# Eight-core graph-network stack: state halves turned by DMA, weight scale from a bound, L0 bias on TensorE

## The chip, the cores and the metric

The kernel runs as one program on the 8 cores of one Trainium2 chip. Each core takes 16 of the 128 graphs and works alone. The metric is the device time of the slowest core, in microseconds. Two timed runs of the kernel before gave 185.69 and 186.63 us, median 186.16 us.

## The reference, cut to what matters

Every graph has 128 nodes with 128 features (`x`) and a 128x128 adjacency `adj`. Four layers follow, each on `relu(layernorm(x))` and each added to `x`:

```
L0:  h = relu(concat(x, (adj / rowsum) @ x) @ W + bias)
L1:  A = (adj != 0);  h = x;  five times:
       m = h @ weight[l];  agg = A^T @ m
       r = sigmoid(agg Wir + h Whr + b);  z = sigmoid(agg Wiz + h Whz + b)
       n = tanh(agg Win + bi + r * (h Whn + bh));  h = (1 - z) * n + z * h
L2:  softplus(xn @ W_self + (I - S adj S) xn @ W_neigh)
L3:  relu(((1 + eps) x + adj @ x) @ W1 + b1) @ W2 + b2
```

`L0 bias` is not zero, and neither are the other biases.

## The kernel before

**Tiling.** A core's 16 graphs are four groups of four, so a group is a tile of 128x512. L1 is 20 *steps*: one group in one of the five layers. `STEP_GROUP` fixes their order as groups 0 1 0 2 1 0 3 2 1 0 3 2 1 0 3 2 1 3 2 3, steps 0 to 19. Up to four groups are in flight, and what is left of L0 and the first parts of L2 and L3 run between the steps. Each engine's program is a hand-written order of small functions, called one after the other at the end of its block. Engines wait on each other through semaphores, and a waiting instruction holds up all that stands behind it on its engine. `BANK_OF` says which of the eight PSUM banks a use takes; `take` makes TensorE (PE) wait until the bank's last reader is done.

**Numbers in halves.** L1 keeps its state transposed, features on the partitions and nodes along a row, and splits every operand into two float16 halves, high and low. One product of operands is then three float16 matmuls (`gate`, L826 to L828).

**One step of L1.** `aggregate(k)` (L849, L850) multiplies the state, nodes on the partitions, by the pattern of the adjacency: eight matmuls into `ps_Q`. ScalarE (ACT) rounds the result to `agg_hi` (L666), VectorE (DVE) makes `agg_lo` (L435). `message_r/z/n` and `state_r/z/h` are three matmuls of 128x512 each. ACT takes the two sigmoids (L671, L677) and the tanh (L684); DVE runs `reset`, `candidate`, `take_new` and `update` (L441, L448, L454, L460); GpSimd (POOL) makes `kept` (L280).

**The turn between two layers.** `update` leaves the new float32 state. Two things are made of it for the group's next step. For the state products ACT rounds it to `state_hi` (L662) and POOL subtracts to get `state_lo` (L275). For `aggregate` the nodes must be on the partitions: PE transposes the float32 state in four pieces into `ps_T` (`transposes`, L762), ACT rounds that to `node_hi` (L652), DVE subtracts to get `node_lo` (L429). In the first layer of a group `node_hi` and `node_lo` come from `rows` instead and the turn goes the other way.

**Weights.** The message weights are folded with the input weights, `msgT[l] @ ihT`, one float32 product for each layer (`fold`, L784). Before, ACT copies each from PSUM into the SBUF tile `wide` (`copy_fold`, L626), beside the loaded `hhT`; DVE takes the largest magnitude of each of the six (L382, with L387 for `hhT`), then of the six (L393). PE turns that column into a row, DVE takes its maximum (L398), PE spreads it over the partitions, and DVE derives the scale `wscale` and what depends on it (`scales`, L402 to L414). Then each of the six weight blocks is split into `w_hi` (ACT, L631) and `w_lo` (DVE, L423). Steps cannot start their gate matmuls ahead of the first split.

**L0.** `l0_turn`, `l0_products`, `l0_owns` and `l0_sum` on PE, copies on ACT, then `add_bias` on POOL (L269), and `gather` on DVE (L365), which waits for the sum and for the bias. Ahead of all of it PE runs 124 filler matmuls (`warm`, L773) and waits for the fold's weights, since `fold(0)` stands ahead of `l0_turn(0)` in PE's order.

**DMA.** SyncE (SP) issues all loads at the start, and the five stores at the end, each behind a wait for its piece.

Of the kernel before, what the change touches and what calls it, by code (L numbers as in the profile page):

```python
# [12 lines left out]
P = 128  # L13
CORES = 8
GRAPHS = 128 // CORES
GB = 4
# [30 lines left out]
BANK_OF = dict(l0_turn="X J X I".split(),  # L47
               l0_products="J I J X".split(),
               l0_owns="I J X I".split(),
               l0_sum="X I J X".split(),  # L50
               message_n="J I X J I X J I X J I X J I X I I J X T".split(),
               out_turn="J I I I".split(),
               lap_turn="J X J X".split(),
               l2_turn="J I Z J T".split(),
               l2_products="J J H Z H".split(),
               l2_sum="T R T I T".split(),
               mix="J H X J T".split(),
               hide0="R R H Z H".split(),
               hide1="Z J Z X R".split(),
               project="I R I J I".split())  # L60
# [46 lines left out]
def gnn_stack_kernel(nc, c):  # L107
    R_, Z_, N_ = range(GATES)
    with ExitStack() as ctx:
# [25 lines left out]
        wide = sb("wide", [P, LAYERS + 1, GATES * P])  # L135
# [3 lines left out]
        ext, top, wscale = sb("ext", [P, LAYERS + 2]), sb("top", [P, 4]), sb("wscale", [P, 1])  # L139
        peak = sb("peak", [1, 1])  # L140
# [8 lines left out]
        fold_bank = [psT, psQ, psR, psZ, psT]  # L149
        ps_row, ps_peak = psR[0:1, 0:P], psR[:, P:P + 1]  # L150
        bank_of = {use: [bank[n] for n in names] for use, names in BANK_OF.items()}

        class Norm:
# [11 lines left out]

        x_loaded, adj_loaded, adjT_loaded = (
# [5 lines left out]
        (folded, copied, fold_extremes, hh_extreme, extreme, row_made, peak_made, spread, scale_link, scales_ready,  # L172
         w_hi_done, w_lo_done) = sems(
            "folded copied fold_extremes hh_extreme extreme row_made peak_made spread scale_link scales_ready w_hi_done "
# [3 lines left out]
         l0_neigh_done, l0_own_done, l0_biased, l0_summed, l0_gathered, x1_done) = sems(  # L178
            "pattern_done row_summed row_safe row_inv_done l0_turned l0_rowsT_done l0_neigh_made l0_own_made "
            "l0_neigh_done l0_own_done l0_biased l0_summed l0_gathered x1_done")  # L180
# [23 lines left out]
        def _(sp):  # L204
# [8 lines left out]

            load_x(0)
# [5 lines left out]
            sp.dma_start(wide[:, LAYERS, :], c["hhT_in"]).then_inc(hh_loaded, 16)  # L220
# [16 lines left out]
        def _(pool):  # L237
# [67 lines left out]

            identity(); root0(0); root0(1); add_bias(0); root0(2); root1(0); add_bias(1); root0(3); add_bias(2)
            state_low(0); root1(1); state_low(1); keep(0); root1(2); add_bias(3); state_low(2); state_low(3); root1(3)
            keep(1); keep(2); state_low(4); keep(3); state_low(5); state_low(6); keep(4); state_low(7); state_low(8)
            keep(5); root_of_sums(0); keep(6); state_low(9); state_low(10); add_loops(0); keep(7); root_of_sums(1); keep(8)
# [7 lines left out]
        def _(dve):  # L317
# [717 lines left out]
```

## Time and profile before

| | us |
|---|---|
| median of the runs shown | 186.16 (185.69 to 186.63) |
| the profiled execution, its own time | 185.37 |
| span of its slowest core, core 7 | 183.1 |
| spans of the eight cores | 180.6 to 183.1 |
| PE busy | 171.4 (94%) |
| DVE busy | 155.2 (85%) |
| ACT busy | 136.5 (75%) |
| POOL busy | 95.9 (52%) |

The span runs from the first to the last instruction of the core; 2.3 us of the execution's own time lie around it. A busy PE is a union of pipelined matmuls whose ends are modelled: each 128x512 matmul is drawn 0.38 us long and the next starts 0.215 us after it. So gaps of PE below some 0.2 us do not show. DVE instructions are drawn with a short overlap in the same way.

### The profile page before, as it was taken

How to read it: one execution, taken by the hardware profiler on the slowest of the kernel's cores; microseconds unless marked ns; L12 is line 12 of the kernel's file. 1: busy time of each engine (PE TensorE's matmuls, PEld its weight loads, DVE VectorE, ACT ScalarE, POOL GpSimd, SP SyncE). 2: the span in 40 equal slices, each digit the busy share in tenths (PEclk: the TensorE clock that was granted, in tenths of full speed). 3: DMA queues.
4: the chain of work that ended last, by engine and by line, in shares of the span. 5: the costliest groups of instructions: out<-in, count | busy, mean ns of one | idle time of the engine just before them, and what ended most of it. 6: DMA issues, size and time to landing. Idle time of an engine off the chain costs nothing.

```text
span 183.1 us, 3732 instructions; the slowest of 8 cores (180.6 to 183.1 us)
## 1 busy us (share of the span) xinstructions
PE 171.4 (94%) x1290; PEld 118.5 (65%) x1290; DVE 155.2 (85%) x450; ACT 136.5 (75%) x250; POOL 95.9 (52%) x103
## 2 busy tenths in 40 slices
PE   7949999998999999799999989999989999999994
PEld 7937899853545655355565546554458689887793
DVE  0357999999999999978997999999999999993942
ACT  2033989897988988496867967758769979898850
POOL 1012556339284485659984758735728273535510
PEclk9987999999999999999999999999999999999999
DMA  5899400000000000000000000000000000001022
GB/s 75 160 298 281 183 4 0 2 4 0 0 0 0 5 0 0 0 4 0 2 0 4 0 0 2 4 0 0 2 4 0 0 5 0 0 4 57 0 102 70
DMA packets 3185, 5.81 MB, mean 32 GB/s; under 512 B 480, under 2 KB 992, under 8 KB 3168
## 3 DMA queue, kind: packets, MB, share of 16 engines
q1 hardware_dynamic: 3168, 5.59, 10.9%
q8 instruction: 10, 0.16, 0.4%
q14 instruction: 7, 0.06, 0.1%
HBM read 4.54 MB, written 1.05 MB: 30 GB/s over the span
## 4 chain that ended last, share of the span: by engine, by line
PE 40%; DVE 35%; ACT 10%; issue 6%; DMA 6%; SPq 1%; DVEq 0%
DMA fold_pack<-fold_in 6%; DVE rgate L441 3%; PE ps_T L762 3%; DVE norm_stats L320 3%; DVE node_lo L429 3%; PE ps_I L964 3%; DVE agg_lo L435 2%; DVE own L365 2%; PE ps_R L828 2%; PE ps_R L826 2%; PE ps_R L827 2%; DVE state L460 2%; PE ps_Z L826 2%; PE ps_Z L828 2%; PE ps_Z L827 2%
## 5 line engine op out<-in xcount | busy, mean ns | idle before, releaser
L275 POOL TENSOR_TENSOR state_lo<-state,state_hi 128x512 f16<-128x512 f32 x20 | 23.6, 1184 | 32.9 <-ACT state_hi L662 21.6
L280 POOL TENSOR_TENSOR kept<-zgate,state 128x512 f32<-128x512 f32 x20 | 25.3, 1270 | 11.4 <-ACT zgate L677 11.3
L249 POOL TENSOR_TENSOR norm_rstd<-norm_var,minus_half 128x4 f32<-128x4 f32 (+1 forms) x18 | 17.0, 945 | 24.7 <-DVE norm_var L332 22.2
L608 ACT ACTIVATE rows<-x,norm_shift,norm_rstd 128x128 f32<-128x128 f32 x48 | 19.8, 483 | 9.4 <-POOL norm_shift L252 9.4
L671 ACT ACTIVATE rgate<-ps_R,brz,gscale 128x512 f32<-128x512 f32 x20 | 15.5, 776 | 6.6 <-PE ps_R L828 6.6
L320 DVE BATCH_NORM_STATS2 norm_stats<-x 128x6 f32<-128x128 f32 x64 | 14.0, 278 | 6.7 <-DMA x<-x_in 6.5
L677 ACT ACTIVATE zgate<-ps_Z,brz,gscale 128x512 f32<-128x512 f32 x20 | 15.6, 778 | 2.6 <-PE ps_Z L828 2.4
L666 ACT ACTIVATE agg_hi<-ps_Q 128x512 f16<-128x512 f32 x20 | 11.9, 596 | 6.0 <-PE ps_Q L850 5.9
L441 DVE SCALAR_TENSOR_TENSOR rgate<-ps_H,bhn,rgate 128x512 f32<-128x512 f32 x20 | 14.9, 745 | 1.6 <-ACT rgate L671 1.4
L773 PE MATMUL ps_H<-filler 128*128 128x128 f16 x196 | 14.2, 240 | 1.1 <-DVE filler L336 1.1
L435 DVE TENSOR_TENSOR agg_lo<-ps_Q,agg_hi 128x512 f16<-128x512 f32 x20 | 13.7, 684 | 1.0 <-ACT agg_hi L666 0.5
L773 PEld LDWEIGHTS ps_H<-filler 128*128 128x128 f16 x196 | 13.6, 110 | 1.1 <-DVE filler L336 1.1
L429 DVE TENSOR_TENSOR node_lo<-ps_T,node_hi 128x512 f16<-128x512 f32 x16 | 10.9, 683 | 2.2 <-ACT node_hi L652 2.2
L849 PE MATMUL ps_Q<-pattern,node_hi 128*128 128x128 f16 x80 | 11.1, 219 | 1.2 <-DVE agg_lo L435 1.0
L850 PE MATMUL ps_Q<-pattern,node_lo 128*128 128x128 f16 x80 | 11.1, 219 | 0.0
L762 PE MATMUL ps_T<-ident,state 128*128 128x128 f32 x64 | 9.8, 276 | 0.9 <-DVE state L460 0.8
L849 PEld LDWEIGHTS ps_Q<-pattern,node_hi 128*128 128x128 f16 x80 | 7.8, 98 | 4.2 <-DVE node_lo L429 2.7
L652 ACT ACTIVATE node_hi<-ps_T 128x512 f16<-128x512 f32 x16 | 9.6, 597 | 1.1 <-PE ps_T L762 0.8
L662 ACT ACTIVATE state_hi<-state 128x512 f16<-128x512 f32 x16 | 10.0, 629 | 0.3 <-DVE state L460 0.2
L762 PEld LDWEIGHTS ps_T<-ident,state 128*128 128x128 f32 x64 | 7.4, 141 | 3.6 <-DVE state L460 2.0
L850 PEld LDWEIGHTS ps_Q<-pattern,node_lo 128*128 128x128 f16 x80 | 7.8, 98 | 1.3
L826 PE MATMUL ps_H<-state_hi,w_hi 128*128 128x512 f16 x20 | 7.6, 379 | 1.0 <-DVE rgate L441 0.9
(273 smaller groups left out, 516.2 us busy)
## 6 DMA issues: line engine op xcount, KB each, us to landing
x<-x_in SPq DMA_DIRECT2D x4, 256.0 KB, 7.4
adjT<-adjT_in SPq DMA_DIRECT2D x4, 256.0 KB, 7.7
adj<-adj_in SPq DMA_DIRECT2D x4, 256.0 KB, 8.1
out<-hid SPq DMA_DIRECT2D x3, 256.0 KB, 2.5
fold_pack<-fold_in SPq DMA_DIRECT2D x1, 512.0 KB, 10.1
late_pack<-late_in SPq DMA_DIRECT2D x1, 448.0 KB, 8.6
out<-hid SPq DMA_DIRECT2D x2, 128.0 KB, 1.9
l_pack<-l_in SPq DMA_DIRECT2D x1, 192.0 KB, 9.1
```

The costliest lines, as they stand in the source:

```text
L249: nc.gpsimd.tensor_tensor(at(n.rstd, part), at(n.var, part), at(minus_half, part), ALU.pow)\
L275: nc.gpsimd.tensor_tensor(state_lo[g][:], state[g][:], state_hi[g][:], ALU.subtract).then_inc(state_ready, 1)
L280: nc.gpsimd.tensor_tensor(kept[g][:], zgate[g][:], state[g][:], ALU.mult).then_inc(kept_done, 1)
L320: last = nc.vector.bn_stats(n.stats[:, b, :], of(x, b))
L429: nc.vector.tensor_tensor(node_lo[g][:], across(rows, GROUPS[g]) if STEP_LAYER[k] == 0 else psT[:], node_hi[g][:], ALU.subtract).then_inc( ...
L435: nc.vector.tensor_tensor(agg_lo[g][:], psQ[:], agg_hi[g][:], ALU.subtract).then_inc(agg_split, 1)
L441: nc.vector.scalar_tensor_tensor(r[:], psH[:], bhn[:], r[:], ALU.add, ALU.mult).then_inc(reset_done, 1)
L608: last = nc.scalar.activation(of(rows, b), of(x, b), ACT.Relu, bias=n.shift[:, b:b + 1], scale=n.rstd[:, b:b + 1])
L762: last = nc.tensor.transpose(seat(ps, b), of(tile, b), ident[:])
L773: nc.tensor.matmul(psH[:, 0:P], filler[:], filler[:], start=True, stop=True)
L849: nc.tensor.matmul(psQ[:, here], node_hi[g][:, here], of(pattern, graph), start=True, stop=False)
L850: last = nc.tensor.matmul(psQ[:, here], node_lo[g][:, here], of(pattern, graph), start=False, stop=True)
```

## The change

- **Turn by DMA.** For steps of layers 1 to 4 `node_hi` and `node_lo` are no longer made from a PE transpose. SP issues two transposing DMAs for each such step, one that turns `state_hi` into `node_hi` and one that turns `state_lo` into `node_lo` (128 KB each, 32 in all). The first waits for `state_hi`, the second for `state_lo`; `aggregate` waits for both to land. `transposes`, `node_high` and `node_low` remain for the four first-layer steps alone.
- **Scale from a bound.** DVE takes the largest magnitude of `ihT`, of `msgT` and of `hhT` right from the loads. PE turns the three columns into a row, DVE reduces it to three values, and forms the larger of 128 x first x second and third. `copy_fold` is gone, the tile `wide` is gone, and `w_hi` and `w_lo` of a folded weight are split straight from the PSUM bank in which PE left it, which is held until then.
- **L0 bias on PE.** `l0_owns` first puts the bias into each graph's seat with a one-row float32 matmul and then accumulates on it. POOL's `add_bias` is gone.
- **New orders** on PE, DVE, ACT and POOL, new banks and new counts of fillers. `fold(0)` now stands behind `l0_sum(0)`, and `fold(2)`, `fold(3)` and `fold(4)` stand between the first steps.

```diff
+            def turn_high(k):
+                g = STEP_GROUP[k]
+                sp.wait_ge(state_hi_done, k + 1)
+                sp.dma_start_transpose(graphs(node_hi[g][:]), state_hi[g][:]).then_inc(hi_turned[g], 16)
+
+            def turn_low(k):
+                g = STEP_GROUP[k]
+                sp.wait_ge(state_ready, k + 1)
+                sp.dma_start_transpose(graphs(node_lo[g][:]), state_lo[g][:]).then_inc(lo_turned[g], 16)
...
+            turn_high(2); turn_low(2); turn_high(4); turn_low(4); turn_high(5); turn_low(5); turn_high(7); turn_low(7)
+            turn_high(8); turn_low(8); turn_high(9); turn_low(9); turn_high(10); turn_low(10); turn_high(11); turn_low(11)
+            turn_low(12); turn_high(12); turn_low(13); turn_high(13); turn_high(14); turn_low(14); turn_high(15)
+            turn_low(15); turn_high(16); turn_low(16); turn_high(17); turn_low(17); turn_high(18); turn_low(18)
+            turn_high(19); turn_low(19)
...
-            def add_bias(g):
-                pool.wait_ge(l0_own_done, g + 1)
-                nc.gpsimd.tensor_tensor(graphs(across(own, GROUPS[g])), graphs(across(own, GROUPS[g])),
-                                        l0_bias.to_broadcast([P, GB, P]), ALU.add).then_inc(l0_biased, 1)
...
+            keep(13); state_low(16); keep(14); state_low(17); keep(15); state_low(18); keep(16); root2(0); keep(17)
+            add_loops(0); scale_adj(2); scale_adj(3); state_low(19); keep(18); root2(1); add_loops(1); add_loops(2)
...
-            def extreme_of_fold(l):
-                dve.wait_ge(copied, l + 1)
-                nc.vector.tensor_reduce(ext[:, l:l + 1], wide[:, l, :], AX, ALU.max, apply_absolute_value=True)\
-                  .then_inc(fold_extremes, 1)
+            def extreme_of_fold():
+
+                dve.wait_ge(fold_loaded, 16)
+                nc.vector.tensor_reduce(ext[:, 0:1], ihT, AX, ALU.max, apply_absolute_value=True)
+                nc.vector.tensor_reduce(ext[:, 1:2], fold_pack[:, GATES * P:], AX, ALU.max, apply_absolute_value=True)\
+                  .then_inc(fold_extreme, 1)
...
             def peak_of_row():
+
                 dve.wait_ge(row_made, 1)
-                nc.vector.tensor_reduce(peak[:], ps_row, AX, ALU.max).then_inc(peak_made, 1)
+                nc.vector.tensor_reduce(peak[:], ps_row.rearrange("o (t p) -> o t p", p=P), AX, ALU.max).then_inc(row_peaks, 1)
+                dve.wait_ge(row_peaks, 1)
+                nc.vector.scalar_tensor_tensor(bound[:], peak[:, 0:1], float(P), peak[:, 1:2], ALU.mult, ALU.mult)\
+                  .then_inc(fold_bound, 1)
+                dve.wait_ge(fold_bound, 1)
+                nc.vector.tensor_tensor(bound[:], bound[:], peak[:, 2:3], ALU.max).then_inc(peak_made, 1)
...
+            constants(); statistics0(0); column_sums(0); sum_rows(0); nonzero(0); extreme_of_fold(); statistics0(1)
+            gather(0); statistics0(2); close0(0); statistics1(0); extreme_of_hh(); sum_rows(1); sum_rows(2); peak_of_row()
+            nonzero(1); node_low(0); scales(); statistics0(3); split_low(0); gather(1); split_low(1); close0(1)
...
+            update(16); aggregate_low(18); take_new(17); leave(1); update(17); statistics2(1); reset(18); clip(1)
+            candidate(18); statistics_of_rows(1); take_new(18); update(18); add_relu(0); leave(2); aggregate_low(19)
...
-            def copy_fold(l):
-                act.wait_ge(folded, l + 1)
-                nc.scalar.activation(wide[:, l, :], fold_bank[l][:, 0:GATES * P], ACT.Copy).then_inc(copied, 1)
...
             def aggregate(k):
                 g = STEP_GROUP[k]
                 if STEP_LAYER[k] == 0:
+                    pe.wait_ge(node_ready, g + 1)
+                    pe.wait_ge(pattern_done, g + 1)
                 else:
+                    pe.wait_ge(hi_turned[g], 16 * STEP_LAYER[k])
+                    pe.wait_ge(lo_turned[g], 16 * STEP_LAYER[k])
                 take(psQ, agg_split, k + 1)
...
-            warm(124); fold(0); l0_turn(0); fold(1); l0_products(0); l0_owns(0); fold(2); fold(3); l0_sum(0); fold(4)
+            warm("T", 148); l0_turn(0); warm("Q", 12); l0_products(0); l0_owns(0); l0_sum(0); fold(0); warm("R", 38)
+            l0_turn(1); fold(1); l0_products(1); row_of_extremes(); l0_owns(1); l0_turn(2); transposes(0); spread_peak()
+            warm("Q", 7); l0_products(2); aggregate(0); l0_sum(1); l0_owns(2); state_z(0); state_r(0); state_h(0)
+            message_r(0); l0_turn(3); message_z(0); l0_sum(2); message_n(0); fold(2); l0_products(3); transposes(1); fold(3)
+            l0_owns(3); aggregate(1); l0_sum(3); fold(4); state_r(1); state_h(1); message_r(1); state_z(1); aggregate(2)
```

## Rows read from the trace of the kernel before

**Rows 1.** Windows, core 7: stretch, length, busy time of each engine, clock, DMA.

```profile
12.75:28.00 15.25, 15.23 (x116) 12.90 (x117) 13.26 (x58) 10.89 (x25) 6.91 (x9) 0.89 0.50 155
28.00:76.30 48.30, 45.07 (x322) 27.37 (x321) 46.79 (x116) 40.94 (x76) 28.05 (x27) 1.00 0.00 1
76.30:99.90 23.60, 23.60 (x148) 13.08 (x146) 19.65 (x31) 18.41 (x30) 16.27 (x13) 1.00 0.01 2
99.90:151.00 51.10, 49.07 (x349) 30.82 (x348) 49.53 (x139) 40.21 (x66) 31.21 (x30) 1.00 0.01 1
151.00:183.10 32.10, 29.11 (x243) 25.19 (x240) 22.19 (x92) 23.14 (x51) 11.54 (x19) 1.00 0.09 33
```

**Rows 2.** The page's chain that ended last, share of the span by engine.

```profile
PE 40%; DVE 35%; ACT 10%; issue 6%; DMA 6%; SPq 1%; DVEq 0%
```

**Rows 3.** Groups by form, core 7: count, busy us, mean ns of one, idle before.

```profile
L429 DVE TENSOR_TENSOR node_lo<-ps_T,node_hi 128x512 f16<-128x512 f32 x16 | 10.9, 683 | 2.2 <-ACT node_hi L652 2.2
L762 PE MATMUL ps_T<-ident,state 128*128 128x128 f32 x64 | 9.8, 276 | 0.9 <-DVE state L460 0.8
L652 ACT ACTIVATE node_hi<-ps_T 128x512 f16<-128x512 f32 x16 | 9.6, 597 | 1.1 <-PE ps_T L762 0.8
L662 ACT ACTIVATE state_hi<-state 128x512 f16<-128x512 f32 x16 | 10.0, 629 | 0.3 <-DVE state L460 0.2
L275 POOL TENSOR_TENSOR state_lo<-state,state_hi 128x512 f16<-128x512 f32 x20 | 23.6, 1184 | 32.9 <-ACT state_hi L662 21.6 <-ACT state_hi L659 11.2
L382 DVE TENSOR_REDUCE ext<-wide 128x1 f32<-128x384 f32 x5 | 2.7, 547 | 0.9 <-ACT wide L626 0.9
L269 POOL TENSOR_TENSOR own<-own,l_pack 128x512 f32<-128x512 f32 x4 | 5.5, 1372 | 2.5 <-ACT own L643 2.5
```

**Rows 4.** Chain of waits by time: start, length, what; one node_lo, four transposes.

```profile
30.60 0.60 DVE node_lo L429
...
110.40 0.44 PE ps_T L762 x4
```

**Rows 5.** Timeline, start of the kernel: start us, us, engine, operation.

```profile
1.06 9.32 PE L773 MATMUL ps_H<-filler 128*128 128x128 f16 x124 [1.06 <-DVE filler L336]
...
12.75 1.65 PE L784 MATMUL ps_T<-fold_pack 128*128 128x384 f32 x2 [2.37 <-DMA fold_pack<-fold_in]
...
20.34 1.13 DVE L365 SCALAR_TENSOR_TENSOR own<-ps_X,row_inv,own 128x128 f32<-128x128 f32 x4
...
33.35 0.21 DVE L414 TENSOR_SCALAR bhn<-column_pack,wscale 128x1 f32<-128x1 f32 x1
```

**Rows 6.** Windows in the load phase, columns as in the first group.

```profile
11.00:12.00 1.00, 0.00 (x0) 0.00 (x0) 0.60 (x1) 0.83 (x3) 0.00 (x0) 1.00 0.99 333
...
13.00:14.00 1.00, 1.00 (x2) 0.48 (x3) 0.60 (x4) 0.00 (x0) 0.00 (x0) 0.50 0.96 247
```

**Rows 7.** DMA issues (KB each, median us to landing) and SP's longest issue.

```profile
out<-hid SPq DMA_DIRECT2D x2, 128.0 KB, 1.9
x<-x_in SPq DMA_DIRECT2D x4, 256.0 KB, 7.4
...
3.12 2.91 SPq L206 DMA_DIRECT2D x<-x_in  x1
```

**Rows 8.** Timeline, updates of steps 0, 5, 10, 17, last aggregate, update 19.

```profile
42.98 0.69 DVE L460 SCALAR_TENSOR_TENSOR state<-ps_J,kept 128x512 f32<-128x512 f32 x1
...
76.34 0.68 DVE L460 SCALAR_TENSOR_TENSOR state<-ps_X,kept 128x512 f32<-128x512 f32 x1
...
99.91 0.68 DVE L460 SCALAR_TENSOR_TENSOR state<-ps_I,kept 128x512 f32<-128x512 f32 x1
...
132.62 0.67 DVE L460 SCALAR_TENSOR_TENSOR state<-ps_J,kept 128x512 f32<-128x512 f32 x1
...
136.81 0.22 PE L850 MATMUL ps_Q<-pattern,node_lo 128*128 128x128 f16 x1
...
150.68 0.69 DVE L460 SCALAR_TENSOR_TENSOR state<-ps_T,kept 128x512 f32<-128x512 f32 x1
```

More of the change, by code:

```diff
@@ L565, in finish @@
                   .then_inc(out_done, 1)
-            constants(); statistics0(0); column_sums(0); sum_rows(0); nonzero(0); statistics0(1); extreme_of_hh()
-            extreme_of_fold(0); sum_rows(1); statistics0(2); gather(0); extreme_of_fold(1); close0(0); extreme_of_fold(2)
-            statistics1(0); extreme_of_fold(3); extreme_of_fold(4); statistics0(3); extreme_of_all(); sum_rows(2)
-            column_sums(1); gather(1); peak_of_row(); close0(1); node_low(0); statistics1(1); scales(); aggregate_low(0)
@@ L571, in _ @@
-            nonzero(1); split_low(0); nonzero(2); split_low(1); nonzero(3); sum_rows(3); gather(2); node_low(1); close0(2)
-            reset(0); candidate(0); statistics1(2); take_new(0); update(0); split_low(2); aggregate_low(1); node_low(2)
-            split_low(3); gather(3); reset(1); close0(3); aggregate_low(2); node_low(3); statistics1(3); candidate(1)
-            aggregate_low(3); reset(2); take_new(1); candidate(2); update(1); column_sums(2); take_new(2); node_low(4)
-            update(2); reset(3); aggregate_low(4); candidate(3); node_low(5); late_weights(); node_low(6); aggregate_low(5)
@@ new lines, in _ @@
+            gather(0); statistics0(2); close0(0); statistics1(0); extreme_of_hh(); sum_rows(1); sum_rows(2); peak_of_row()
+            nonzero(1); node_low(0); scales(); statistics0(3); split_low(0); gather(1); split_low(1); close0(1)
+            aggregate_low(0); statistics1(1); column_sums(1); reset(0); split_low(2); gather(2); candidate(0); close0(2)
+            node_low(1); take_new(0); nonzero(2); update(0); sum_rows(3); statistics1(2); aggregate_low(1); split_low(3)
+            gather(3); close0(3); statistics1(3); reset(1); aggregate_low(2); candidate(1); node_low(2); take_new(1)
@@ new lines, in _ @@
+            update(1); reset(2); candidate(2); aggregate_low(3); column_sums(2); take_new(2); update(2); nonzero(3)
+            reset(3); candidate(3); aggregate_low(4); split_low(4); take_new(3); node_low(3); update(3); reset(4)
+            candidate(4); aggregate_low(5); column_sums(3); take_new(4); update(4); reset(5); aggregate_low(6); safe_sums()
+            candidate(5); take_new(5); split_low(5); aggregate_low(7); reset(6); update(5); candidate(6); take_new(6)
+            update(6); reset(7); aggregate_low(8); candidate(7); late_weights(); take_new(7); aggregate_low(9); update(7)
@@ L656, in state_high @@
                 if STEP_LAYER[k] == 0:
[L657 removed]
+                    act.wait_ge(turned, g + 1)
                     nc.scalar.activation(state[g][:], psT[:], ACT.Copy)
@@ L967, in _ @@
             pe.wait_ge(filler_set, 1)
-            warm(124); fold(0); l0_turn(0); fold(1); l0_products(0); l0_owns(0); fold(2); fold(3); l0_sum(0); fold(4)
-            l0_turn(1); warm(12); l0_products(1); l0_owns(1); l0_turn(2); warm(20); l0_products(2); l0_owns(2); l0_sum(1)
-            row_of_extremes(); transposes(0); warm(24); spread_peak(); l0_turn(3); warm(8); aggregate(0); l0_products(3)
-            l0_owns(3); l0_sum(2); warm(8); state_r(0); message_r(0); state_z(0); message_z(0); transposes(1); state_h(0)
```

293 lines of the change are left out of this document (137 added, 156 removed).

## The prediction

> **What bounds the kernel now.** I first read the windows by stretch, cut at the start of the steps, at the updates of steps 5 and 10, and at the end of step 19 [rows 1]. From 28 to 76.3 us DVE is busy 46.79 of 48.30 us and from 99.9 to 151 it is busy 49.53 of 51.10: there DVE sets the pace. From 76.3 to 99.9 PE is busy 23.60 of 23.60 while DVE has 4 us of gaps: there PE does. From 151 on neither is full; that is the last group's way through L2 and L3. The chain that ended last says the same, 40% PE and 35% DVE [rows 2]. So the reader is to see two nearly full engines that take turns; work taken off one alone would be worth little beyond its own stretches. The step pace follows from the updates [rows 8]: step 0 to 5 takes 33.4 us (6.7 a step, with L0 between), 5 to 10 takes 23.6 (4.7), 17 to 19 takes 18.1.
>
> **The turns.** Taken off, for each of 16 turns: four transposes on PE, one node_hi on ACT, one node_lo on DVE [rows 3]. What they cost on a full engine is their spacing, which the chain shows: 0.60 us for a node_lo and 0.44 us for four transposes [rows 4]. By their starts five of the 16 node_lo lie between 28 and 76.3, five between 76.3 and 99.9, and six behind. Where DVE bounds: 5 x 0.60 = 3.0 and 6 x 0.60 = 3.6 us. Where PE bounds: 5 x 0.44 = 2.2 us. ACT loses 16 x 0.60 = 9.6 us; it bounds nowhere, so I count nothing.
>
> **What the turn costs instead.** Before, update to node_lo is 0.66 (transposes, as drawn) + 0.60 + 0.68 = 1.9 us. After, it is state_hi 0.63, state_lo 1.18 [rows 3] and then a DMA; the high half's DMA runs beside state_lo. The trace has no transposing DMA. Low bound of its price: 1.9 us, a plain store of the same 128 KB in a quiet queue. High bound: 7.4 us, a load of 256 KB in the crowded start [rows 7]. I take 2.5, since it is nearest to the store in bytes and in an idle queue, and add something for the turning. A turn then takes 0.63 + 1.18 + 2.5 = 4.3, which is 2.4 us more. A group's next turn comes three or four steps later, 13 us or more at the paces above, so most of it lies beside other groups' steps. Two rounds are only two steps long: 0 to 2, and 17 to 19. There I charge half of it each, 2.4 us together.
>
> **Queues passed.** SP's 32 issues stand behind the last load and ahead of the stores; an issue of a plain copy takes some 0.4 us, at worst 2.91 [rows 7], and SP has nothing else to do until the first store near 165 us. For steps 12 and 13 the low half stands ahead of the high one in SP's order, so the high one starts only once state_lo is there: 1.2 us later, with about a step of cover. `aggregate` now also depends on POOL: state_low(19) stands behind keep(17), add_loops(0) and two scale_adj, 1.3 + 2 x 1.0 us. Behind a waiting aggregate(19) on PE stand state_r(19), message_r(19) and the turns of groups 1 and 2. DVE runs some 8.5 us of other work between update(17) and aggregate_low(19); POOL 3.8, DMA 2.5 and aggregate with agg_hi 1.3 make 7.6, so it just fits.
>
> **The start.** Before, PE sits from 10.4 to 12.75 waiting for fold_pack, with its granted clock then at 0.50 [rows 5, 6], the 1.2 GHz level, and l0_turn(0) comes behind that fold at 14.2. After, 148 fillers at 9.32/124 = 0.075 us end at 12.2, `rows` are ready at 11.8, and nothing ahead of l0_turn(0) waits for fold_pack. Turn 0.7, copy 0.6, products 1.1, copy 0.6, owns beside it, sum 1.1 and semaphores bring l0_sum(0) to 17.0, so gather(0) starts 3.3 us before its 20.34 [rows 5]. DVE work in order then gives: gather, statistics0(2), close0(0), statistics1(0) until 21.9; extreme_of_hh 22.4; two sum_rows 24.6; peak 25.4; nonzero, node_low(0) 26.4; scales 27.4 against 33.56. But 5 us of these 6.2 are DVE work put off behind the scale (statistics0(3), gather(1), close0(1), statistics1(1), column_sums(1)), and DVE is the bound behind it. What counts is DVE time saved: up to 28 us DVE has 15.25 - 13.26 = 2.0 us of gaps [rows 1], of which I take 1.0. The reductions: five at a spacing of 0.50 and the small one go, 2.65 us [rows 3]; in come 384 columns (0.50), 640 (estimated 0.8 from the 384-column row), and two one-element operations with their waits, 0.4. That saves 0.95. Start together: 2.0 us.
>
> **Edits priced at nothing.** The bias: POOL loses 4 x 1.37 us [rows 3], but gather(0) waited last for the sum. PE gains 16 one-row matmuls, each between 0 and the 0.11 us of a 128x128 float32 pass, at most 1.8 us, in place of fillers. The five copies off ACT: ACT is at 10.9 of 15.25 there. Splitting from PSUM: same counts. Held banks: a bank waits for its split, which DVE runs before the bank's next gate; without that cover one step's Z or J would come some 0.6 us late. New orders: nothing by themselves.
>
> **Sum.** 3.0 + 2.2 + 3.6 + 2.0 = 10.8 saved, 2.4 given back, 0 in the last 32 us: 8.4. The profiled execution's own 185.37 becomes 177.0. The median of the runs shown stands 0.8 above that execution, so I predict 177.8 us.
>
> **Rivals.** *A, more comes off (0.10).* The earlier scale lets PE start the gates 6.2 us sooner and PE, not DVE, proves the limit; nothing of the 2.4 is seen. For: PE is at 94%. Against: DVE is full from 28 to 76.3. Then 10.8 + 4.2 = 15.0 go: 171.2.
>
> *B, the latency shows (0.20).* Group 3 is turned four times (steps 10, 14, 17, 19) and comes last. If each of its turns is exposed, 4 x 2.4 = 9.6 is given back in place of 2.4: 185.0, no change. For: the last rounds are short and POOL's queue stands in the way. Against: DVE is full of others' work while group 3 waits.
>
> *C, the DMA queue becomes the bound (0.18), slower.* Place: SP's queue. 32 transposes must pass between state_hi(2), about 38.1 us (update 0 at 42.98 less 6.2, plus 0.69 and 0.63), and the last aggregate, at 136.8 now [rows 8]. That is 98.7/32 = 3.1 us each: above this the change loses, if they do not overlap. At 4.65, the middle of my bounds, the last one lands at 38.1 + 148.8 = 186.9; the 46.3 us from the last aggregate to the end, the 2.3 around the span and the 0.8 give 236. Against: plain loads overlap in the queue and move 333 GB/s [rows 6], 0.4 us for 128 KB. For: no row shows that turned ones do.
>
> The trace has PE transposes at 0.11 us apiece in a row and no DMA transpose. The Trainium skill, VectorE: DVE Perf Modes, section The three transpose paths, gives 1309 ns for a 128x128 bf16 turn by DMA; taken four times it would make 5.2 us a DMA, and by my sum this kernel would end as in rival C. Against that, the Trainium skill, Advanced Engine Details and Errata, section X-Bar Transpose (TRN2), says turning DMAs are as fast as plain ones, which would make it the forecast. No run here shows either yet.
>
> *D, the change does not do what it says.* If fold_pack still held the start, only 1.0 us would be lost: it lies inside the forecast.
>
> **Chances.** Forecast 0.52 (its own range 174 to 181), A 0.10, B 0.20, C 0.18. The range is 170 to 190: it takes in A and B and leaves C out. A measurement of this kernel can tell 2%, 3.7 us, from no change: faster means under 182.4, slower over 189.9. Faster: 0.52 + 0.10 + 0.05 of B = 0.67. Within: 0.15 of B. Slower: 0.18.
>
> **What would show it.** Turn: the median landing of node_hi and node_lo near 2.5 us; over 3.1 with SP always issuing means C. PE: no wait at `aggregate` but at steps 2 and 19; waits on the DMAs in rounds of group 3 mean B. Start: gather(0) near 17.0 and scales ready near 27.4. Pace: steps 5 to 10 in 21.4 us instead of 23.6. End: update(19) near 142, and 32 us behind it as before. The forecast is wrong if the DMA's price is off by more than 1 us either way with its cover gone, if PE takes over as the bound in the outer stretches, or if the new orders open gaps on DVE that the old ones did not have.

## The result, and the profile after

The changed kernel takes 188.24 us (median, 187.36 to 190.96); the kernel before, on the same chips, 185.73 (184.78 to 186.63). The ratio is 1.0143, 95% interval 1.0107 to 1.0179: slower, by a little over 1%, where 177.8 us and a gain of over 4% were forecast. The time lies inside the range of 170 to 190, the sign is on the other side; of the prediction's three bands it is the middle one, "within" 2%, which had a chance of 0.15. Medians are of all executions; the ratios, here and below, leave out those in which the cores of one die ran at a lower clock and took longer.

From the page of the changed kernel (core 6): the span, TensorE's busy time, the chain that ended last by engine, and the two kinds of DMA that are new (median us from issue to landing).

```profile
span 186.4 us, 3681 instructions; the slowest of 8 cores (181.8 to 186.4 us)
PE 176.2 (95%) x1276; PEld 120.4 (65%) x1276; DVE 145.3 (78%) x432; ACT 127.8 (69%) x229; POOL 91.4 (49%) x99
PE 54%; DVE 27%; issue 6%; ACT 5%; DMA 5%; POOL 1%; SPq 1%; DVEq 0%
node_hi<-state_hi SPq DMA_TRANSPOSE x16, 2.4
node_lo<-state_lo SPq DMA_TRANSPOSE x16, 2.5
```

The work left DVE as meant (155.2 to 145.3 us) and the DMAs cost what was forecast. But PE, which was to lose 16 x 4 transposes (16 turns of four), is busy 4.8 us longer, and its share of the chain rose from 40% [rows 2] to 54%.

Windows of the changed kernel, columns as in [rows 1]: the start, the stretches between the updates of steps 5, 10 and 19, the end, and one microsecond of the start.

```profile
12.75:32.60 19.85, 19.29 (x137) 15.49 (x134) 10.97 (x50) 9.91 (x21) 5.07 (x7) 0.86 0.40 118
32.60:79.74 47.14, 46.56 (x284) 28.16 (x283) 40.63 (x109) 37.77 (x70) 23.77 (x24) 0.99 0.14 28
79.74:99.18 19.44, 19.44 (x121) 9.94 (x120) 16.87 (x31) 14.94 (x23) 15.92 (x14) 1.00 0.29 58
99.18:153.43 54.25, 50.29 (x358) 30.82 (x357) 48.70 (x141) 39.92 (x64) 34.10 (x32) 1.00 0.23 36
...
28.00:29.00 1.00, 1.00 (x5) 1.00 (x6) 0.03 (x1) 0.00 (x0) 0.00 (x0) 0.50 0.00 0
```

In the first stretch PE is busy 19.29 of 19.85 us, and DVE, full before, only 10.97. The granted clock there is 0.86 on average, and at 28 us it is 0.50, the 1.2 GHz level.

Timeline of the changed kernel, VectorE: gather(0), the end of `scales`, the updates of steps 0, 5, 10, 17 and 19.

```profile
18.81 1.13 DVE L380 SCALAR_TENSOR_TENSOR own<-ps_I,row_inv,own 128x128 f32<-128x128 f32 x4 [5.31 <-PE ps_I L770]
...
32.62 0.20 DVE L430 TENSOR_SCALAR bhn<-column_pack,wscale 128x1 f32<-128x1 f32 x1
...
46.98 0.69 DVE L474 SCALAR_TENSOR_TENSOR state<-ps_X,kept 128x512 f32<-128x512 f32 x1
...
79.74 0.68 DVE L474 SCALAR_TENSOR_TENSOR state<-ps_J,kept 128x512 f32<-128x512 f32 x1
...
99.18 0.69 DVE L474 SCALAR_TENSOR_TENSOR state<-ps_I,kept 128x512 f32<-128x512 f32 x1
...
133.89 0.68 DVE L474 SCALAR_TENSOR_TENSOR state<-ps_X,kept 128x512 f32<-128x512 f32 x1
...
153.43 0.69 DVE L474 SCALAR_TENSOR_TENSOR state<-ps_X,kept 128x512 f32<-128x512 f32 x1
```

Laid against the updates in [rows 8], the stretches differ by (us, after less before; the last two columns are the kernels E6, both repairs, and E8, no turns at all, from below, read in the same way):

| stretch | before | after | difference | E6 less before | E8 less before |
|---|---|---|---|---|---|
| start to update 0 | 42.98 | 46.98 | +4.00 | -3.90 | -3.60 |
| update 0 to 5 | 33.36 | 32.76 | -0.60 | -1.98 | -2.85 |
| 5 to 10 | 23.57 | 19.44 | -4.13 | -4.14 | -4.14 |
| 10 to 17 | 32.71 | 34.71 | +2.00 | -0.24 | -0.31 |
| 17 to 19 | 18.06 | 19.54 | +1.48 | +1.47 | +1.45 |
| 19 to the end | 32.42 | 32.97 | +0.55 | +0.49 | +0.55 |
| span | 183.1 | 186.4 | +3.30 | -8.30 | -8.90 |

So the change gained most between updates 5 and 10, and lost that again at the start, between 10 and 17, and from 17 on. The chain that ended last shows the first two losses (start us, length, what):

```profile
14.44 0.41 PE ps_J L827 x2
14.85 0.42 PE ps_J L828 x2
...
27.17 0.72 PE ps_X L827 x2
27.90 0.72 PE ps_X L828 x2
...
100.15 1.19 SPq L227
101.39 4.30 DMA node_hi<-state_hi
105.73 0.23 PE ps_Q L860
```

L827 is the one-row bias matmul, L828 the product that accumulates on it, two instructions each. A pair takes 0.83 us; the product alone took 0.22 before, since in the chain of before eight of these instructions take 0.89. L227 is SP issuing the low turn of step 13, which waited for `state_lo`. The high half had been ready at 98.9 us, but its turn stands behind, is issued at 101.39, 2.5 us later, and lands 4.30 us after that, with `aggregate` waiting.

**Theory:** the alternation of one-row and 128-row matmuls costs some 1.5 us a group, and the slow clock behind it the rest of the start; SP's order costs the stretch 10 to 17; turns by DMA are right. **Rivals:** the turn's latency itself (B), the queue as a bound (C), the new orders or the new scale being worse than the old.

### The profile page after: what moved, and what is told of

It reads as the page before. It is cut to its first block, busy times and chain, and to the rows that moved or that the text cites. A ratio compares the mean times of both kernels' runs of the same rounds, so it can differ in the third digit from the quotient of the medians.

```text
span 186.4 us, 3681 instructions; the slowest of 8 cores (181.8 to 186.4 us)
## 1 busy us (share of the span) xinstructions
PE 176.2 (95%) x1276; PEld 120.4 (65%) x1276; DVE 145.3 (78%) x432; ACT 127.8 (69%) x229; POOL 91.4 (49%) x99
## 3 DMA queue, kind: packets, MB, share of 16 engines
HBM read 4.54 MB, written 1.05 MB: 30 GB/s over the span
## 4 chain that ended last, share of the span: by engine, by line
PE 54%; DVE 27%; issue 6%; ACT 5%; DMA 5%; POOL 1%; SPq 1%; DVEq 0%
PE ps_T L779 6%; DMA node_hi<-state_hi 5%; DVE state L474 3%; DVE norm_stats L335 3%; DVE x L482 2%; PE ps_Z L842 2%; PE ps_Z L841 2%; PE ps_Z L840 2%; PE ps_R L842 2%; PE ps_R L841 2%; PE ps_R L840 2%; PE ps_Z L770 2%; DVE rgate L455 2%; PE ps_I L770 2%; DVE rows L529 2%
## 5 line engine op out<-in xcount | busy, mean ns | idle before, releaser
L269 POOL TENSOR_TENSOR norm_rstd<-norm_var,minus_half 128x4 f32<-128x4 f32 (+1 forms) x18 | 17.6, 980 | 45.5 <-DVE norm_var L347 35.2
L860 PE MATMUL ps_Q<-pattern,node_hi 128*128 128x128 f16 x80 | 11.4, 223 | 2.7 <-DMA node_hi<-state_hi 2.1
L779 PE MATMUL ps_T<-filler 128*128 128x128 f16 x148 | 11.1, 253 | 1.1 <-DVE filler L351 1.1
L779 PEld LDWEIGHTS ps_T<-filler 128*128 128x128 f16 x148 | 10.9, 117 | 1.1 <-DVE filler L351 1.1
L840 PE MATMUL ps_R<-agg_hi,w_hi 128*128 128x512 f16 x20 | 7.6, 380 | 0.0
L840 PE MATMUL ps_Z<-state_hi,w_hi 128*128 128x512 f16 x20 | 7.6, 379 | 0.0
L841 PE MATMUL ps_Z<-state_lo,w_hi 128*128 128x512 f16 x20 | 7.6, 379 | 0.0
L842 PE MATMUL ps_Z<-state_hi,w_lo 128*128 128x512 f16 x20 | 7.6, 379 | 0.0
```

The costliest lines, as they stand in the source:

```text
L269: nc.gpsimd.tensor_tensor(at(n.rstd, part), at(n.var, part), at(minus_half, part), ALU.pow)\
L779: nc.tensor.matmul(ps[:, 0:P], filler[:], filler[:], start=True, stop=True)
L840: nc.tensor.matmul(ps[:], w_hi[:, layer, w_at], hi, start=start, stop=False)
L860: nc.tensor.matmul(psQ[:, here], node_hi[g][:, here], of(pattern, graph), start=True, stop=False)
```

## The experiments

All times are medians on the same chip as runs of the kernel before, and each ratio is to those.

**E1, the bias on POOL again.** In the changed kernel the one-row matmuls go, `add_bias` comes back on POOL and `gather` waits for it.

```diff
-                    nc.tensor.matmul(seat(ps, b), ones_row[:], l0_bias[0:1, 0], start=True, stop=False)
-                    last = nc.tensor.matmul(seat(ps, b), of(rowsT, b), l0_w[:, 0, :], start=False, stop=True)
+                per_graph(ps, rowsT, lambda b: l0_w[:, 0, :], GROUPS[g]).then_inc(l0_own_made, 1)
...
+            identity(); root0(0); root0(1); add_bias(0); root0(2); root1(0); state_low(0); add_bias(1); root0(3)
```

> The changed kernel with the L0 bias put on by POOL again, as before; all else as changed. Theory 1 (the one-row bias matmuls are what it costs): in the changed kernel a group's l0_owns takes 3.3 us on PE (eight passes of 0.41 to 0.42 us a pair) where it took 0.89, 2.4 us a group, 9.7 in all, and PE's granted clock falls to 0.50 behind the second group. So here l0_owns takes 0.89 again, scales are ready near 27, no stretch at 0.50 behind l0_owns, update(0) comes 5 to 8 us before the 46.98 of the changed kernel, and the time falls by 5 to 8 us, to 180 to 183. Theory 2 (the turns by DMA cost it): the start gains but the late steps stall as before, and under 2 us of it reach the end.

Measured: 183.46 us, ratio 0.9879 (0.9817 to 0.9941), update 0 at 42.99 us, 4.0 earlier where 5 to 8 were expected. Undoing the bias alone turns the change from a loss into a gain. It isn't the cheapest way: DVE's `gather` now waits 5.3 us for POOL, in three waits together.

**E2, the bias on PE with 128 rows.** The bias is laid out in all 128 partitions, so the identity times it gives the same sum, in as many instructions as the one-row form.

```diff
-                    nc.tensor.matmul(seat(ps, b), ones_row[:], l0_bias[0:1, 0], start=True, stop=False)
+                    nc.tensor.matmul(seat(ps, b), ident[:], l0_bias[:, 0], start=True, stop=False)
```

> The changed kernel with the same number of bias matmuls, but each with the identity as its 128-row operand and the bias on all 128 rows, in place of the one row of ones. It tells the count of matmuls from their one row. If it is the switch between one row and 128 rows: each graph's bias costs 0.22 us and l0_owns 1.8 us a group instead of 3.3, update(0) 3 to 5 us earlier, time 182 to 185. If it is the count alone: l0_owns stays at 3.3 us and the time at 188.

Measured: 180.47 us, ratio 0.9715 (0.9638 to 0.9793): 7.8 us less than the changed kernel, by one operand. Its chain, and its timeline of VectorE (gather(0), end of `scales`, update 0):

```profile
14.61 0.22 PE ps_J L827 x2
14.84 0.22 PE ps_J L828 x2
...
91.49 1.17 SPq L227
92.71 5.22 DMA node_hi<-state_hi
```

```profile
17.44 0.87 DVE L380 SCALAR_TENSOR_TENSOR own<-ps_I,row_inv,own 128x128 f32<-128x128 f32 x3 [4.13 <-PE ps_I L770]
...
27.35 0.21 DVE L430 TENSOR_SCALAR bhn<-column_pack,wscale 128x1 f32<-128x1 f32 x1
...
39.42 0.68 DVE L474 SCALAR_TENSOR_TENSOR state<-ps_X,kept 128x512 f32<-128x512 f32 x1
```

A pair takes 0.44 in place of 0.83, so a group 1.8 in place of 3.3. The scale is ready at 27.6, forecast 27.4, where it was at 32.8. The clock of this core stays at 1.00 from 22 to 36 us. Update 0 comes 7.56 us earlier. Three groups' owns lie ahead of it, 3 x 1.5 = 4.6 us, and the slow stretch of the changed kernel, from about 27.1 to 34.0 us, cost half of its 6.9 us, 3.4; together 8.0, near enough to the 7.56. The split is an estimate; no run has the one without the other.

**E3, one wide bias matmul a group.** The one-row form, but once over the 512 columns of a group, so the number of rows changes twice a group and not eight times.

```diff
-                for b in GROUPS[g]:
-                    nc.tensor.matmul(seat(ps, b), ones_row[:], l0_bias[0:1, 0], start=True, stop=False)
+                nc.tensor.matmul(ps[:].rearrange("p (b d) -> p b d", d=P), ones_row[:], l0_bias[0:1].to_broadcast([1, GB, P]), start=True, stop=False)
```

> The changed kernel with one one-row matmul of 512 columns for each group in place of four of 128: two switches between one row and 128 rows a group instead of eight. If the switches are the price (some 0.2 us each over the plain pass), l0_owns takes 2.0 to 2.3 us a group and the time is 180 to 183. If a one-row matmul costs by its columns, it stays near 3 us and the time at 185 to 188.

Measured: 182.04 us, ratio 0.9849 (0.9782 to 0.9917), and no slow clock in the start. Its chain, first group:

```profile
14.35 1.05 PE ps_J L826 x2
15.40 1.09 PE ps_J L828 x8
```

This tells the rows apart from the switching. The same eight products take 0.89 with nothing beside them, here 1.09, 0.20 more for one change from one row to 128. The wide matmul itself takes 1.05, where four times the 0.22 of E2 would be 0.88: 0.17 more for the other change. In the changed kernel a matmul takes 0.41 where 0.22 is its own time, again 0.19 for each change, eight to a group. So what costs is not that a matmul has one row, but each passage from one row count to the other. The owns of a group take 2.14 us here and 1.8 in E2, 1.0 us over three groups; by the ratios the two kernels are 2.5 apart, with intervals that overlap.
**E4, the one-row bias put into the kernel before, and E5, the 128-row form put there.** `add_bias` goes from POOL, all else stays.

```diff
-                per_graph(ps, rowsT, lambda b: l0_w[:, 0, :], GROUPS[g]).then_inc(l0_own_made, 1)
+                for b in GROUPS[g]:
+                    nc.tensor.matmul(seat(ps, b), ones_row[:], l0_bias[0:1, 0], start=True, stop=False)
+                    last = nc.tensor.matmul(seat(ps, b), of(rowsT, b), l0_w[:, 0, :], start=False, stop=True)
+                last.then_inc(l0_own_made, 1)
```

> The kernel before with only the bias moved to PE by one-row matmuls, POOL's add_bias gone, orders else as before. Theory 1: l0_owns 3.3 us a group instead of 0.89; the first groups lie on the way to gather, so slower by 3 to 7 us, 189 to 193. Theory 2 (bias is harmless): within 1 us of before.

Measured: 197.12 us, ratio 1.0636 (1.0567 to 1.0706), update 0 at 55.66 in place of 42.98, clock 0.70 on average from 30 to 40 us. That is beyond the 189 to 193 that were expected. So the loss at the start belongs to the bias and not to the new orders; in the old ones it is larger.

> The kernel before with the bias moved to PE by 128-row matmuls with the identity, in place of the one-row ones. Theory 1 (the one-row operand is what slowed the same edit to 197.1): l0_owns takes 1.8 us a group, the clock does not fall behind it, and the time is 185 to 188. Theory 2 (PE has no room for any bias matmul there): 190 or more.

Measured: 187.97 us, ratio 1.0133 (1.0091 to 1.0176), update 0 at 46.69. So 9.2 us of E4's 11.4 are the row changes and the clock. The clock of its slowest core stays at 1.00 from 20 to 50 us. What is left shows that even the cheap form is no gain where PE's order is unchanged; PE is busy 9.98 of 10.00 us from 20 to 30 there, so that it has no room for more matmuls is the likely reason.

**E6, SP's order for steps 12 and 13,** on top of E2.

```diff
-            turn_low(12); turn_high(12); turn_low(13); turn_high(13); turn_high(14); turn_low(14); turn_high(15)
+            turn_high(12); turn_low(12); turn_high(13); turn_low(13); turn_high(14); turn_low(14); turn_high(15)
```

> The changed kernel with the 128-row bias, and on SP the high halves of steps 12 and 13 turned ahead of the low ones. In the 128-row bias kernel state_hi(13) is there at 90.2 us, but its turn stands behind the low one and is issued at 92.7 as the second of four back to back, lands 5.2 us later at 97.9, and update(12) comes 9.3 us after update(11). Theory 1 (SP's order and queue stretch that turn): the high half lands near 93 and the low one near 94.5, the gap from update 11 to 12 falls by about 3 us, and since DVE has work waiting, 1 to 3 us of it reach the end: 177.5 to 179.5. Theory 2 (PE and DVE make it good later, or the next turn waits instead): within 1 us of 180.5.

Measured: 177.92 us, ratio 0.9604 (0.954 to 0.9667), 2.5 us less than E2. Update 12 follows update 11 by 5.2 us, in E2 by 9.3, and after update 5 no wait of PE for a turn is left; the one that stands ahead of it, at 56.4 us, is 0.75 us long. Not all of E2's gap was the DMA: between updates 10 and 17 the granted clock of its slowest core is 0.95 on average, in E6 1.00. Windows of E6 between updates 0, 5, 10 and 16 (cut up to 0.5 us behind them; the first begins at 28 us):

```profile
28.00:70.70 42.70, 41.95 (x272) 25.56 (x271) 39.62 (x104) 36.96 (x70) 24.19 (x25) 1.00 0.16 32
70.70:90.20 19.50, 19.50 (x122) 9.97 (x120) 16.93 (x30) 15.22 (x23) 15.96 (x13) 1.00 0.26 55
90.20:120.00 29.80, 29.79 (x181) 15.59 (x180) 26.85 (x62) 21.16 (x33) 18.08 (x17) 1.00 0.32 54
```

In these 92 us PE is short of work for 0.8, and DVE has 8.6 us of gaps: PE is now the limit there.

**E7, the same swap alone:** the edit of E6 in the changed kernel, with the one-row bias kept.

> The changed kernel with its one-row bias kept; in SyncE's order the high half of steps 12 and 13 stands ahead of the low one. If the two losses add up, it takes off what it took off beside the cheap bias, 2.5 us: about 185.7, the kernel before again. If the late start hides the transfers (everything is shifted by the same wait), nothing: 188.2.

Measured: 187.09 us, ratio 1.0052 (1.0014 to 1.009), by the ratios 0.9% or 1.7 us less than the changed kernel. Between the two expectations, nearer to adding up. The two losses are separate, and by the medians the late start hides a third of the second (1.7 of 2.5 us come off), no more than the intervals of the ratios, 0.7 us either way, allow for.

**E8, no turns at all,** on top of E2: the 32 DMAs go, and the aggregates of layers 1 to 4 wait for `state_lo` alone. This kernel leaves out the turn: these aggregates multiply the halves of the first layer.

```diff
-                    pe.wait_ge(hi_turned[g], 16 * STEP_LAYER[k])
-                    pe.wait_ge(lo_turned[g], 16 * STEP_LAYER[k])
+                    pe.wait_ge(state_ready, k + 1)
```

> The changed kernel with the 128-row bias and without any turn by DMA: aggregates of layers 1 to 4 multiply the halves left from layer 0 (this part of the computation is left out) and wait only for the low half of the state. It prices the turn's latency and the queue under the new orders. Theory 1 (turns are covered but for the stretch after step 11 and the last round): the time falls by 2 to 5 us, to 175.5 to 178.5, the most of it between updates 10 and 16 and 17 and 19. Theory 2 (the late steps are bound by DVE and PE): within 1 us of 180.5.

Measured: 175.97 us, ratio 0.9522 (0.9467 to 0.9577). Set beside E6, all 16 turns together cost 1.5 (by the ratios) to 1.9 us; the intervals of the ratios overlap, the executions themselves do not (175.87 to 176.52 and 176.57 to 177.98). The forecast charged 2.4. Rivals B (9.6) and C are out. By the table nearly all of it lies between updates 0 and 5 (0.87 us), and 0.02 between 17 and 19, where the forecast had put half of its charge. Windows from update 0 to update 17, before and in E8:

```profile
42.98:132.62 89.64, 86.15 (x533) 46.92 (x534) 83.67 (x165) 71.09 (x120) 58.92 (x51) 1.00 0.00 1
39.38:121.72 82.34, 82.34 (x509) 43.76 (x508) 74.78 (x165) 65.13 (x108) 56.38 (x49) 1.00 0.00 1
```

With the turns gone altogether no gap of PE is drawn, and DVE has 7.6 us of them. The 7.3 us saved are 3.5 of gaps on PE closed and 3.8 of its work.

**E9, the turns by DMA in the old orders.** `transposes`, `node_high` and `node_low` of layers 1 to 4 are dropped from the kernel before, `state_high` stands in the place of `node_high`, and SP turns in the order of the steps.

```diff
+            for k in range(STEPS):
+                if STEP_LAYER[k]:
+                    turn_high(k); turn_low(k)
...
-            gate_z(0); split_high(3); gate_n(0); l0_own(3); aggregate_high(1); state_high(2); node_high(2); normal1(2)
+            gate_z(0); split_high(3); gate_n(0); l0_own(3); aggregate_high(1); state_high(2); normal1(2)
```

> The kernel before with only the turns moved to DMA: the 16 later-layer transposes, node_hi and node_lo gone, state_hi put where node_hi stood in ACT's order, all other orders as before. Theory 1 (turns are fine, the bias is the cost): PE loses 7 us and DVE 9.6 us of work; faster by 2 to 8 us, 178 to 184. Theory 2 (the turn's latency and SP's issues of 1.2 us each cost what they save): same or slower, 185 to 192, with waits of aggregate on the turned halves. The orders leave less room for a turn than those of the changed kernel, so an outcome near 186 stays open between them.

Measured: 213.55 us, ratio 1.1486 (1.1398 to 1.1574), far above the 192 that was the upper end expected. Its two largest waits (total us, times, longest), and one turn from its chain:

```profile
ACT agg_hi L680 <- PE ps_Q L867: 31.9, 16, 5.4
PEld ps_Q L866 <- issue: 30.7, 13, 5.5
```

```profile
62.74 2.41 DMA node_hi<-state_hi
65.15 1.46 issue
66.61 0.26 PE ps_Q L866
```

The DMAs land as fast as in the changed kernel (2.4 and 2.5 us), so the queue isn't the bound. But PE stands at nearly every aggregate: here it came to it 3.09 us before the 66.61 at which it starts, 0.8 us after `state_hi` was made. "issue" is time for which the trace names no releaser; the low half was issued at 63.97 us, and with a landing of 2.5 it is there at 66.5, so it is the low half that PE waits for at the end. The order leaves the DMA uncovered; its price is the same as in the changed kernel.

**E10, the old orders without turns:** E9 less its 32 DMAs, with the edit of E8.

> The kernel before in its old orders, with PE's transposes, node_high and node_low left out for layers 1 to 4 and no transposing DMA in their place: the aggregates of these layers multiply the first layer's halves and wait for state_lo alone. That leaves out the turn (part of the computation). It tells what the 213.6 us of the old orders with the DMA turns are made of. If it is the landing of the DMA, some 2.4 us on each of 16 rounds behind state_lo in an order with no room for it, it comes out below the kernel before, about 176 to 180. If what costs is that aggregate now waits for state_lo at all, at a place of the old order that stood only behind node_lo, it stays above 195.

Measured: 187.92 us, ratio 1.0109 (1.0069 to 1.0149). Not the 176 to 180 of the one expectation and not the 195 of the other. The page's waits of this kernel have, among the longest:

```profile
PEld ps_Q L862 <- POOL state_lo L286: 9.2, 6, 3.4
```

So of E9's loss 25.6 us go with the DMAs, 1.6 for each of the 16 turns. Part of that is the clock behind the waits: the slowest core's mean is 0.943 in E9 and 0.982 here, which by the two levels comes to 24 and 7 us at 0.50 (an estimate), and costs up to half of the difference, 8.7 us. The 2.1 that are left, though the work of the turns is gone, fit the wait for `state_lo`, 9.2 us here, which would eat in the old order what leaving the work out should have saved. In the new orders the DMAs cost 1.5 to 1.9 us: that is what the new orders gain. Between updates 17 and 19 this kernel takes 17.99 us and behind them 32.43, as before (18.06 and 32.42); the changed kernel, E6 and E8 take 1.5 and 0.5 us more. That loss goes with the new orders, and not with the turns.

**E11, `state_low(19)` first on POOL,** on top of E6.

```diff
-            add_loops(0); scale_adj(2); scale_adj(3); state_low(19); keep(18); root2(1); add_loops(1); add_loops(2)
+            state_low(19); add_loops(0); scale_adj(2); scale_adj(3); keep(18); root2(1); add_loops(1); add_loops(2)
```

> The changed kernel with the 128-row bias and the high halves of steps 12 and 13 first (177.9 us), and on GpSimd state_low(19) ahead of add_loops(0) and the two scale_adj. If the last turn of group 3 is held by GpSimd's queue, up to its 3.3 us come off the wait for the last aggregate: 175 to 176.5. If that wait is covered by other work of VectorE, as the prediction reckoned, it stays at 177.9; if group 0's last layers are then late, it is slower by up to 1 us.

Measured: 183.46 us, ratio 0.9887 (0.9849 to 0.9924), 5.5 slower than E6, outside every expectation. Timeline of E11, first POOL, then DVE, and windows of two stretches behind them:

```profile
125.28 1.16 POOL L290 TENSOR_TENSOR state_lo<-state,state_hi 128x512 f16<-128x512 f32 x1 [3.89 <-ACT state_hi L668]
126.39 1.27 POOL L300 TENSOR_TENSOR self_adjT<-adjT,self_loop 128x512 f32<-128x512 f32 x1
127.62 2.04 POOL L312 TENSOR_TENSOR adj<-adj,sums 128x512 f32<-128x512 f32 x2
129.62 1.27 POOL L295 TENSOR_TENSOR kept<-zgate,state 128x512 f32<-128x512 f32 x1
```

```profile
125.84 3.91 DVE L529 TENSOR_SCALAR rows<-x,norm_mv 128x128 f32<-128x128 f32 x4
129.67 1.25 DVE L531 TENSOR_SCALAR l_inner<-norm_mv 128x4 f32<-128x4 f32 x1
130.83 0.69 DVE L462 TENSOR_TENSOR ps_X<-ps_X,rgate 128x512 f32<-128x512 f32 x1
```

```profile
132.00:136.00 4.00, 1.56 (x6) 1.16 (x7) 3.22 (x13) 3.94 (x7) 2.88 (x4) 0.66 0.03 6
136.00:140.00 4.00, 4.00 (x24) 3.03 (x23) 3.93 (x20) 1.44 (x4) 2.02 (x2) 0.50 0.00 0
```

And the same place in E6:

```profile
124.22 1.16 POOL L290 TENSOR_TENSOR state_lo<-state,state_hi 128x512 f16<-128x512 f32 x1 [0.65 <-ACT state_hi L668]
...
124.79 2.29 DVE L529 TENSOR_SCALAR rows<-x,norm_mv 128x128 f32<-128x128 f32 x4
```

In E6 POOL has done the other three pieces by the time `state_hi(19)` is there, and starts `state_lo` 0.65 us after its last work; the queue that the prediction worried about costs nothing. In E11 POOL idles 3.89 us and then does those pieces beside DVE's `clip(1)`. Its four instructions take 0.87 together elsewhere, 2.29 in E6 and 3.91 in E11, and the one behind them 1.25 in place of 0.16. That puts update 18 off by 2.7 us more, on top of 1.0 by which the profiled core of E11 was behind at update 17 already. PE then has 1.56 us of work in four, its clock falls to 0.66 on average in these and to 0.50 in the next four, and update 19 comes 2.5 us later still. Both kernels have the same instructions; only what stands beside what has changed.

**E12, `candidate(18)` ahead of `clip(1)` on DVE,** on top of E6.

```diff
-            update(16); aggregate_low(18); take_new(17); leave(1); update(17); statistics2(1); reset(18); clip(1)
-            candidate(18); statistics_of_rows(1); take_new(18); update(18); add_relu(0); leave(2); aggregate_low(19)
+            update(16); aggregate_low(18); take_new(17); leave(1); update(17); statistics2(1); reset(18); candidate(18)
+            clip(1); statistics_of_rows(1); take_new(18); update(18); add_relu(0); leave(2); aggregate_low(19)
```

> The changed kernel with the 128-row bias and the high halves of steps 12 and 13 first (177.92 us, ratio 0.9604), and in VectorE's order candidate(18) ahead of clip(1). There clip(1)'s four tensor_scalar take 2.29 us beside GpSimd's state_lo(19) and kept(18), 0.86 where GpSimd is idle, and the tanh of step 18 waits 2.32 us for candidate(18) behind them. If those blocked instructions are on the path of the last group, update(18) comes some 1.5 us earlier and the kernel takes 176.4 to 176.9. If the path there is TensorE's (19.12 of 21.00 us busy), update(18) comes earlier but update(19) does not, and it stays at 177.9.

```profile
127.16 0.70 DVE L462 TENSOR_TENSOR ps_X<-ps_X,rgate 128x512 f32<-128x512 f32 x1 [0.72 <-PE ps_X L842]
127.77 1.07 DVE L529 TENSOR_SCALAR rows<-x,norm_mv 128x128 f32<-128x128 f32 x4
```

Measured: 177.20 us, ratio 0.9572 (0.9512 to 0.9632). `clip(1)` takes 1.07 in place of 2.29 us, but from update 17 to 19 only 0.34 us come off, and the ratio isn't told apart from E6's. The time lies between the two expectations. The slowed instructions were on that stretch's path only in part. E6 and E12 are the best versions, some 4% under the kernel before and 5.5% under the changed one.

## Why the prediction was wrong

**The step that failed: the bias, under "Edits priced at nothing".** It gave PE 16 one-row matmuls at 0 to 0.11 us for a pass, at most 1.8 us in all, in place of fillers. The size was wrong by the changes of row count, which no row of before shows: 0.19 us each, 8 to a group, 6 us in all on top of 3.5 us of passes (each matmul is two instructions, which the term also left out). And the cover was wrong: only fillers were to give way, but the owns of groups 0 to 2 are on the path to update 0, and PE's granted clock fell to 0.50 behind the second. The one-row form alone, with its consequences, measures 7.8 us against the same bias with 128 rows (E2). One-row matmuls next to 128-row ones stand nowhere in [rows 1 to 8]; the term was bounded by the plain pass from both sides instead of by something farther off.

**The second: SP's order for steps 12 and 13, under "Queues passed".** "1.2 us later, with about a step of cover" was wrong in both halves. An issue of a turn takes SP 1.2 us, not 0.4, so the high half was issued 2.5 us after `state_hi`; it landed 4.3 to 5.2 us after its issue where several turns stood back to back, not 2.5; and `aggregate` stood waiting for it. It measures 2.5 us beside the cheap bias (E6) and 1.7 beside the dear one (E7).

The two together are 10.3 of the 10.4 us between 177.8 and 188.24. With both mended the kernel takes 177.92 us. By the ratio that is 7.4 us off 185.73, where 8.4 were forecast.

**The third: "Where DVE bounds", by which eleven of the turns were priced at 0.60 us of DVE.** From update 0 to 17 DVE is not what bounds the changed orders. In the kernel before PE was no less full there than DVE, 86.15 and 83.67 of 89.64 us; with the turns left out PE is busy throughout (E8). So what counted was PE's work and PE's gaps.

**That the mended kernel agrees is therefore partly luck.** The start was to give 2.0 and gives 3.9 in E6. From update 0 to 17 the forecast has 8.2 (3.0 + 2.2 + five of the six 0.60) less 1.2, so 7.0, and E6 gives 6.4: nearly the size, by another mechanism. Behind update 17 it has 0.6 less 1.2, a loss of 0.6, and E6 loses 2.0. The shorter stretches of the table say less, since the new orders also move work from one to the next: from 5 to 10 PE runs 27 instructions fewer, 20 of which are transposes of the state, and from 10 to 17 only 5 fewer, though 20 such transposes are gone there too.

What the 2.0 us behind update 17 are is known in part. The turns are not their cause, since E8 has them too, nor is the bias on PE, since E1 takes 19.6 us from 17 to 19 as well; E10, in the old orders, has not. From 17 to 19 PE runs 165 instructions in E8 and 144 before, so the new orders put more work there. Of the slowed `clip(1)`, 1.4 us on DVE, E12 took away what it could: 0.34 us came off. Which of the moved pieces costs the rest stays open.

**What held.** The turn's price: 2.4 and 2.5 us, 2.5 forecast. What all turns cost: 1.5 to 1.9, 2.4 forecast (E8). Rival C, the queue as a bound, is out: it needed over 3.1 us for each of the 32 DMAs, and even where little covers them they cost 25.6/32 = 0.8 each (E9, E10). Rival A had PE as the limit; that is so in E6 and E8, but it brought no more saving than the forecast's. By the Trainium skill, VectorE: DVE Perf Modes, section The three transpose paths, with its 1309 ns taken four times, a DMA would take 5.2 us; the landings of 2.4 don't bear that reading out. Nor is it quite as fast as plain, the reading from Advanced Engine Details and Errata, section X-Bar Transpose (TRN2): a store of 128 KB in the changed kernel lands in 1.9. Rival B, the latency shown in every round, is what E9 does to the old orders and E8 excludes for the new ones. The scale: once the bias is mended, ready at 27.6 in E2, forecast 27.4; gather(0) at 17.4, forecast 17.0, so rival D is out as well. `aggregate(19)` "just fits" behind POOL's queue: it does (E11).

**"New orders: nothing by themselves"** was wrong both ways. They cost 2.0 us behind update 17, as above. And the forecast had the DMA's latency covered by the 13 us to a group's next turn: that distance was there in the old orders too, and there 25.6 us came on top. The cover lies in the orders, and by the waits of E9 in where `aggregate` stands in PE's; no run separates PE's order from those of the other engines.

## What to carry to other kernels

A one-row matmul put between full ones isn't priced by its columns: count the changes of row count, about 0.2 us each in these traces, or use an operand that fills the rows. Where two engines are nearly full, as PE and DVE were here, work that goes off one is not worth its length: look at which of them has gaps left afterwards. Where an engine's work is replaced by a DMA's latency, look for the place of the waiting instruction in its engine's order, not for the time until the result is used. And where an edit moves work onto an engine that is full in that stretch, "in place of fillers" must be shown for each piece, since late work also costs the clock of what comes behind it.

## What the runs showed that was not expected

- Each passage between one-row and 128-row float32 matmuls took 0.19 to 0.20 us (changed kernel, E3).
- PE was drawn busy without a gap through the one-row owns of the second group, and still its granted clock fell from 1.00 to 0.50 there, until about 34 us. Five of the eight cores are at 0.50 from 28 to 32 us; cores 2 and 5 stay at 1.00 from 24 to 36, and they have the two shortest spans, 181.8 and 183.7 us. What in those matmuls lets the clock fall isn't shown. In E11 the clock fell in and behind a stretch in which PE was busy 1.56 us of 4.
- SP takes 1.2 us to issue one turning DMA of 128 KB, and several behind each other land after up to 5.2 us.
- Four float32 tensor_scalar on DVE went from 0.87 us to 2.29 and 3.91 while POOL ran tensor_tensor; single ones took 1.30 us, about one POOL instruction. The Trainium skill, SBUF — State Buffer, section Who interferes with whom, says that the two engines share a port pair which tensor_scalar can take in a two-port mode, and that the later one is blocked for the whole instruction of the other; these rows agree.
